# Five of 44 units of a tile copied out of PSUM by ScalarE and multiplied in SBUF by GpSimd

## The chip, the cores and the metric

The kernel runs on one core of one Trainium2 chip. The metric is the device time of one execution in microseconds (us), taken from the device and not from the host. Times are compared between runs on the same chip.

## What is computed

There are 4096 samples, each with 32 fields of 64 numbers. For every pair of fields i < j (496 pairs) a 64x64 matrix of its own projects field i, and the result is multiplied element by element with field j:

```python
v_i = feature_emb[:, idx_i, :]
v_j = feature_emb[:, idx_j, :]
proj = jnp.einsum('bpe,pfe->bpf', v_i, W)
return proj * v_j
```

All numbers are float32. The output is 4096 x 496 x 64, some 520 MB, against 33.6 MB of input and 8 MB of weights (the profile counts 41.94 MB read from HBM and 520.09 MB written).

## The kernel before

The samples are cut into 32 tiles of 128, one sample to a partition. The weights are loaded once and stay in SBUF (`w`). For each tile the same work is done:

- **Load.** ScalarE's queue issues one DMA of the tile's inputs (1 MB) into one of the two halves of `x_rows` (line 184). It is issued a tile ahead.
- **Turn.** TensorE transposes the inputs in two halves of eight 128x128 blocks into PSUM (line 211), and ScalarE copies each half to `x_turned` (line 189). The second half is turned before step 6, the first half of the next tile before step 18.
- **Multiply by W.** A tile has N = 22 steps of two units, an even and an odd one: unit 2p is an even field's stretch of pairs, unit 2p+1 an odd field's. TensorE writes a unit into one of four PSUM slots of 1024 columns (lines 248 and 256); step s takes slots `slots_of(s)`, and so a slot comes round every second step. `wait_for_slot` holds TensorE until the unit that had the slot is done.
- **Multiply by field j.** VectorE (DVE) takes the units in order. Each is one instruction (line 294; steps 20 and 21 have more) that reads the slot and `x_rows` and writes `stage` in SBUF. After each unit it raises `unit_done`.
- **Store.** The output row of a tile is cut into seven stores of 3776, 3264, 2752, 2240, 1728, 1216 and 896 KB. SyncE (SP) issues each on its one queue when `unit_done` has reached the last unit of that store (line 164). The last units are 7, 15, 23, 31, 35, 39 and 43. `stage` has six places; store 6 shares place 2 with store 2. Before DVE writes the first unit of a store, it waits for the DMA that last read that place (`stored`): store 6 of a tile (its first unit is 40) waits for store 2 of the same tile, and store 2 waits for store 6 of the tile before.

All engines run the 32 tiles by `over_tiles`: the first and the last by themselves and the other thirty in a hardware loop of two tiles.

What the units of the change are: unit 3 has 896 columns and belongs to store 0; unit 9 has 1024 and belongs to store 1; unit 19, 896, store 2; unit 27, 640, store 3; unit 33, 896, store 4. The units that stand behind them up to the last unit of their store are 4, 5, 6 (1024, 1024, 832 columns); 10 to 14 (704, 640, 1024, 1024, 576); 20, 21, 22 (512, 512, 832); 28, 29, 30 (512, 512, 576); and 34 alone (832). GpSimd (POOL) has no work inside the tiles: it only builds the identity matrix at the start.

Of the kernel before, what the change touches and what calls it, by code (L numbers as in the profile page):

```python
# [36 lines left out]
def plan_steps():  # L37
# [7 lines left out]
    for evens, odds in (((16,), (17,)), ((18,), (19,)), ((20,), (21,)), ((22,), (23,)), ((24, 26), (25, 27)),  # L45
# [5 lines left out]
STEPS = plan_steps()  # L51
N = len(STEPS)
UNITS = 2 * N
FIRST_STEP_OF_GROUP = [min(s for s in range(N) for side in STEPS[s] for p in side if p[0] // 2 == g)
                       for g in range(GROUPS)]

# [1 line left out]

TURN_SECOND_BEFORE = 6
TURN_NEXT_BEFORE = 18  # L60
assert TURN_SECOND_BEFORE < FIRST_STEP_OF_GROUP[GROUPS // 2] <= TURN_NEXT_BEFORE
assert (N + 2) % 2 == 0

# [35 lines left out]
def build(nc, x, wt, out):  # L99
    with ExitStack() as ctx:  # L100
# [3 lines left out]
        def sem(name):  # L104
            return ctx.enter_context(nc.semaphore(name))
# [14 lines left out]
        even_multiplied = sem("even_multiplied")  # L120
        odd_multiplied = sem("odd_multiplied")
        unit_done = sem("unit_done")
        stored = [sem(f"stored{place}") for place in range(PLACES)]

        block = ctx.enter_context(nc.Block())
# [32 lines left out]
        @block.sync  # L158
        def _(sp):
            def tile(t, buffer, first, last):  # L160
                for k in range(STORES):
                    sp.wait_ge(unit_done, t * UNITS + LAST_UNIT_OF_STORE[k] + 1)
                    a, n = STORE_START[k], STORE_COLS[k]
                    sp.dma_start(out[bass.ds(t * P, P), a:a + n], stage_of(k)).then_inc(stored[STORE_PLACE[k]], 16)

            for g in range(GROUPS):
                a, n = GROUP_START[g], GROUP_PAIRS[g] * EMBED
                sp.dma_start(w[:, a:a + n], wt[:, a:a + n]).then_inc(w_landed[g], 16)
            over_tiles(sp, tile)

            for place in range(PLACES):
                sp.wait_ge(stored[place], 16 * STORES_AT[place] * TILES)

        @block.gpsimd
        def _(pool):
# [2 lines left out]
            nc.gpsimd.affine_select(out=identity[:, :], in_=identity[:, :], compare_op=NOT_EQUAL, fill=1.0,  # L178
                                    base=0, pattern=[[-1, P]], channel_multiplier=1).then_inc(identity_ready, 1)

        @block.scalar
        def _(act):
            def load_x(t, buffer):
                act.dma_start(x_rows[:, buffer, :], x[bass.ds(t * P, P), :]).then_inc(x_landed[buffer], 16)

            def evacuate_turned(count, half, slot):
                act.wait_ge(half_turned, count)
                a = half * GROUPS // 2
                nc.scalar.activation(x_turned[:, a:a + GROUPS // 2, :],  # L189
                                     slot[:, :].rearrange("p (g b) -> p g b", b=P), COPY).then_inc(x_turned_ready, 1)  # L190

            def tile(t, buffer, first, last):
                if not last:
                    if not first:

                        act.wait_ge(unit_done, t * UNITS)
                    load_x(t + 1, 1 - buffer)
                evacuate_turned(2 * t + 2, 1, slots_of(SECOND_STEP)[0])
                if not last:
                    evacuate_turned(2 * t + 3, 0, slots_of(NEXT_STEP)[0])  # L200

            load_x(0, 0)
            evacuate_turned(1, 0, FIRST_TURN_SLOT)
            over_tiles(act, tile)

        @block.tensor
        def _(pe):
            def turn(buffer, half, slot):
                for n in range(GROUPS // 2):
                    g = half * GROUPS // 2 + n  # L210
                    last = nc.tensor.transpose(slot[:, n * P:(n + 1) * P],  # L211
                                               x_rows[:, buffer, g * P:(g + 1) * P], identity[:, :])
                last.then_inc(half_turned, 1)

            def wait_for_slot(t, s, half, first, last):


                before = s - 2
                if before == SECOND_STEP and half or before == NEXT_STEP and (half or last):
                    before -= 2  # L220
                if before == SECOND_STEP:
                    pe.wait_ge(x_turned_ready, 2 * t + 2)
                elif before == NEXT_STEP:
                    pe.wait_ge(x_turned_ready, 2 * t + 3)
                elif before >= 0:
                    p = before - (before > SECOND_STEP) - (before > NEXT_STEP)
                    pe.wait_ge(unit_done, t * UNITS + 2 * p + half + 1)
                elif not first:
                    pe.wait_ge(unit_done, (t - 1) * UNITS + 2 * (before + N) + half + 1)

            def multiply(t, buffer, p, first, last):
                s = step_of(p)
                even, odd = (pieces(side) for side in STEPS[p])
                even_slot, odd_slot = slots_of(s)
                if p == 0:
                    pe.wait_ge(x_turned_ready, 2 * t + 1)
                if p == FIRST_STEP_OF_GROUP[GROUPS // 2]:
                    pe.wait_ge(x_turned_ready, 2 * t + 2)
                if first:
                    for g in range(GROUPS):  # L240
                        if FIRST_STEP_OF_GROUP[g] == p:
                            pe.wait_ge(w_landed[g], 16)
                for n in range(max(len(even), len(odd))):
                    if n == 0:
                        wait_for_slot(t, s, 0, first, last)
                    if n < len(even):
                        i, col, wcol, cols = even[n]
                        done = nc.tensor.matmul(even_slot[:, col:col + cols], x_turned[0:EMBED, i // 2, :],  # L248
                                                w[0:EMBED, wcol:wcol + cols], start=True, stop=True)
                        if n == len(even) - 1:  # L250
                            done.then_inc(even_multiplied, 1)
                    if n == 0:
                        wait_for_slot(t, s, 1, first, last)
                    if n < len(odd):
                        i, col, wcol, cols = odd[n]
                        done = nc.tensor.matmul(odd_slot[:, col:col + cols], x_turned[EMBED:P, i // 2, :],  # L256
                                                w[EMBED:P, wcol:wcol + cols], start=True, stop=True)
                        if n == len(odd) - 1:
                            done.then_inc(odd_multiplied, 1)

            def tile(t, buffer, first, last):
                for p in range(N):
                    if p == TURN_SECOND_BEFORE:
                        wait_for_slot(t, SECOND_STEP, 0, first, last)
                        turn(buffer, 1, slots_of(SECOND_STEP)[0])
                    if p == TURN_NEXT_BEFORE and not last:
                        pe.wait_ge(x_landed[1 - buffer], x_landings(t + 1, 1 - buffer))
                        wait_for_slot(t, NEXT_STEP, 0, first, last)
                        turn(1 - buffer, 0, slots_of(NEXT_STEP)[0])
                    multiply(t, buffer, p, first, last)  # L270

            pe.wait_ge(identity_ready, 1)
            pe.wait_ge(x_landed[0], x_landings(0, 0))
            turn(0, 0, FIRST_TURN_SLOT)
            over_tiles(pe, tile)

        @block.vector
        def _(dve):
            def tile(t, buffer, first, last):
                dve.wait_ge(x_landed[buffer], x_landings(t, buffer))  # L280
                opened = set()
                for p in range(N):
                    for half in range(2):
                        multiplied = (even_multiplied, odd_multiplied)[half]
                        dve.wait_ge(multiplied, t * N + p + 1)
                        slot, col = slots_of(step_of(p))[half], 0
                        for i, j, pairs in STEPS[p][half]:
                            k, n = STORE_OF_FIELD[i], pairs * EMBED
                            if k not in opened:
                                opened.add(k)  # L290
                                if not first or STORE_PLACE[k] in STORE_PLACE[:k]:
                                    dve.wait_ge(stored[STORE_PLACE[k]], stores_before(t, k))
                            a = (first_pair(i) + j - i - 1) * EMBED - STORE_START[k]
                            done = nc.vector.tensor_tensor(stage_of(k)[:, a:a + n], slot[:, col:col + n],  # L294
                                                           x_rows[:, buffer, j * EMBED:j * EMBED + n], MULT)
                            col += n
                        done.then_inc(unit_done, 1)
# [24 lines left out]
```

## Time and profile before

| what | us |
|---|---|
| median of 3 runs (1347.3 to 1348.15) | 1347.57 |
| profiled execution, its own time | 1347.56 |
| its span, first to last instruction | 1345.7 |
| TensorE busy (modelled ends) | 1252.3 |
| DVE busy, 1504 instructions | 1181.2 |
| ScalarE busy | 66.8 |
| GpSimd busy | 0.7 |
| DMA, mean over the span | 418 GB/s |

The profile is one execution; its own time exceeds its span by 1.9 us and equals the median to 0.01 us. A busy time counts an engine's instructions and not those of its queue that issue DMAs. The DMA share is the mean busy share of 16 DMA engines, by the time their packets took. "Time to landing" runs from the issue of a DMA to the last of its packets on the last of the 16 engines. A wait is put down to what came last by the profile. KB are 1024 bytes and GB/s are 10^9 bytes.

### The profile page before, as it was taken

To read this page: it belongs to the slowest core of one execution; us is meant where nothing else is said; L and a number is where in the kernel's file an instruction comes from. 1 tells how busy PE (TensorE), PEld (TensorE's weight loads), DVE (VectorE), ACT (ScalarE), POOL (GpSimd) and SP (SyncE) were. 2 spreads that over 40 slices of the span, in tenths; PEclk is the share of its full clock that TensorE was granted. 3 is DMA by queue.
4 is the path that set the end of the run, shared out by engine and by line. 5 is a ranking of instruction groups with operands and counts; after the bars stand their busy time and mean duration, and the time that the engine had idled before them with its cause. 6 is when DMAs were issued, how large, how long until landed. Compare 5 with 4: busy or idle time off the path is not lost. (4 is left out here: it accounts for less than half of the span.)

```text
span 1345.7 us, 16145 instructions
## 1 busy us (share of the span) xinstructions
PE 1252.3 (93%) x5504; PEld 665.6 (49%) x5504; DVE 1181.2 (88%) x1504; ACT 66.8 (5%) x65; POOL 0.7 (0%) x6
## 2 busy tenths in 40 slices
PE   6999999999999999999999999999999999999995
PEld 3555445555444554545544555545455455455453
DVE  4989988899889899898998898988989888989886
ACT  0000000000000000000000000000000000000000
POOL 0000000000000000000000000000000000000000
PEclk9999999999999999999999999999999999999998
DMA  9999999999999999999999999999999999999999
GB/s 394 422 429 430 429 422 424 412 419 419 428 413 415 429 417 417 418 418 414 418 421 423 410 405 432 426 422 416 425 417 420 411 411 429 415 428 423 419 386 384
DMA packets 39177, 562.18 MB, mean 418 GB/s; under 512 B 4480, under 2 KB 4864, under 8 KB 10496
## 3 DMA queue, kind: packets, MB, share of 16 engines
q1 hardware_dynamic: 34560, 528.50, 93.8%
q10 hardware_dynamic: 4608, 33.56, 5.9%
q8 instruction: 6, 0.10, 0.0%
q14 instruction: 3, 0.02, 0.0%
HBM read 41.94 MB, written 520.09 MB: 418 GB/s over the span
## 5 line engine op out<-in xcount | busy, mean ns | idle before, releaser
L294 DVE TENSOR_TENSOR stage<-slot,x_rows 128x512 f32<-128x512 f32 (+15 forms) x1504 | 1181.2, 855 | 153.8 <-PE slot L248 129.9
L248 PE MATMUL slot<-w,x_turned 64*128 64x512 f32 (+5 forms) x2624 | 1046.7, 529 | 71.4 <-DVE stage L294 70.3
L256 PE MATMUL slot<-w,x_turned 64*128 64x512 f32 (+3 forms) x2368 | 955.0, 535 | 0.8
L256 PEld LDWEIGHTS slot<-w,x_turned 64*128 64x128 f32 x2368 | 395.5, 187 | 404.9 <-DVE stage L294 253.0
L248 PEld LDWEIGHTS slot<-w,x_turned 64*128 64x128 f32 x2624 | 421.2, 186 | 239.6 <-DVE stage L294 214.7
L189 ACT ACTIVATE x_turned<-slot 128x1024 f32<-128x1024 f32 x64 | 65.5, 1023 | 1239.2 <-PE slot L211 1239.2
L211 PE MATMUL slot<-identity,x_rows 128*128 128x128 f32 x512 | 70.8, 282 | 8.7 <-DMA x_rows<-x 8.7
L211 PEld LDWEIGHTS slot<-identity,x_rows 128*128 128x128 f32 x512 | 55.5, 142 | 22.8 <-issue 19.0
L189 ACT ACT_TABLE_LOAD x1 | 1.3, 1283 | 1.2 <-PEq L315 1.2
L178 POOL TENSOR_SCALAR_AFFINE_SELECT identity<-identity 128x128 f32<-128x128 f32 x1 | 0.3, 292 | 0.2 <-POOL identity L176 0.2
L176 POOL MEMSET identity<- 128x128 f32 x1 | 0.2, 204 | 0.3 <-POOLq L315 0.3
L315 POOL MEMSET const-bfloat16-1.0<- 128x1 bf16 x1 | 0.1, 102 | 0.0
L315 POOL MEMSET const-uint8-127<- 128x1 uint8 x1 | 0.1, 102 | 0.0
L315 POOL MEMSET const-float32-0.0<- 128x1 f32 x1 | 0.1, 98 | 0.2 <-issue 0.2
L315 POOL MEMSET const-float32-1.0<- 128x1 f32 x1 | 0.1, 98 | 0.0
## 6 DMA issues: line engine op xcount, KB each, us to landing
out<-stage SPq DMA_DIRECT2D x32, 3776.0 KB, 14.6
out<-stage SPq DMA_DIRECT2D x32, 3264.0 KB, 13.9
out<-stage SPq DMA_DIRECT2D x32, 2752.0 KB, 14.0
out<-stage SPq DMA_DIRECT2D x32, 2240.0 KB, 14.1
out<-stage SPq DMA_DIRECT2D x32, 1728.0 KB, 16.1
out<-stage SPq DMA_DIRECT2D x32, 1216.0 KB, 15.6
x_rows<-x ACTq DMA_DIRECT2D x32, 1024.0 KB, 10.4
out<-stage SPq DMA_DIRECT2D x32, 896.0 KB, 14.7
```

The source lines that it names most:

```text
L176: nc.gpsimd.memset(identity[:, :], 0.0).then_inc(identity_zeroed, 1)
L178: nc.gpsimd.affine_select(out=identity[:, :], in_=identity[:, :], compare_op=NOT_EQUAL, fill=1.0, base=0, pattern=[[-1, P]], channel_multi ...
L189: nc.scalar.activation(x_turned[:, a:a + GROUPS // 2, :], slot[:, :].rearrange("p (g b) -> p g b", b=P), COPY).then_inc(x_turned_ready, 1)
L211: last = nc.tensor.transpose(slot[:, n * P:(n + 1) * P], x_rows[:, buffer, g * P:(g + 1) * P], identity[:, :])
L248: done = nc.tensor.matmul(even_slot[:, col:col + cols], x_turned[0:EMBED, i // 2, :], w[0:EMBED, wcol:wcol + cols], start=True, stop=True)
L256: done = nc.tensor.matmul(odd_slot[:, col:col + cols], x_turned[EMBED:P, i // 2, :], w[EMBED:P, wcol:wcol + cols], start=True, stop=True)
L294: done = nc.vector.tensor_tensor(stage_of(k)[:, a:a + n], slot[:, col:col + n], x_rows[:, buffer, j * EMBED:j * EMBED + n], MULT)
L315: nc = bacc.Bacc("TRN2", target_bir_lowering=False, num_devices=1)
```

## The change

Five units of each tile (`COPIED`: 3, 9, 19, 27, 33) are taken from DVE. ScalarE copies the unit from its PSUM slot into its place in `stage`; GpSimd then multiplies that stretch of `stage` in place by field j. TensorE's wait for a copied unit's slot is now a wait for ScalarE's copy. DVE's count of done units leaves the copied ones out, and before DVE does the last unit of a store that holds a copied unit, it waits for GpSimd. So SP still waits for `unit_done` alone. ScalarE's work follows the steps now, and the load of the next tile's inputs is issued behind step 1 and not at the start of the tile.

```diff
+COPIED = [2 * p + 1 for p in (1, 4, 9, 13, 16)]
+DVE_UNITS = UNITS - len(COPIED)
...
+LOAD_X_BEHIND = 1
...
-                    sp.wait_ge(unit_done, t * UNITS + LAST_UNIT_OF_STORE[k] + 1)
+                    sp.wait_ge(unit_done, t * DVE_UNITS + dve_units_to(LAST_UNIT_OF_STORE[k]))
...
+            def tile(t, buffer, first, last):
+                for u in COPIED:
+                    (i, j, pairs), = STEPS[u // 2][u % 2]
+                    k, n = STORE_OF_FIELD[i], pairs * EMBED
+                    a = (first_pair(i) + j - i - 1) * EMBED - STORE_START[k]
+                    pool.wait_ge(unit_copied, t * len(COPIED) + copied_to(u))
+                    nc.gpsimd.tensor_tensor(stage_of(k)[:, a:a + n], stage_of(k)[:, a:a + n],
+                                            x_rows[:, buffer, j * EMBED:j * EMBED + n], MULT) \
+                        .then_inc(copied_multiplied, 1)
...
+            def copy_unit(t, u, first):
...
+                act.wait_ge(odd_multiplied, t * N + u // 2 + 1)
+                if not first or STORE_PLACE[k] in STORE_PLACE[:k]:
+                    act.wait_ge(stored[STORE_PLACE[k]], stores_before(t, k))
+                nc.scalar.activation(stage_of(k)[:, a:a + n], slots_of(step_of(u // 2))[u % 2][:, 0:n], COPY) \
+                    .then_inc(unit_copied, 1)
+
+            def tile(t, buffer, first, last):
+                for p in range(N):
+                    if p == TURN_SECOND_BEFORE:
+                        evacuate_turned(2 * t + 2, 1, slots_of(SECOND_STEP)[0])
+                    if p == TURN_NEXT_BEFORE and not last:
+                        evacuate_turned(2 * t + 3, 0, slots_of(NEXT_STEP)[0])
+                    for u in (2 * p, 2 * p + 1):
+                        if u in COPIED:
+                            copy_unit(t, u, first)
+                    if p == LOAD_X_BEHIND and not last:
+                        if not first:
+
+                            act.wait_ge(unit_done, t * DVE_UNITS)
+                            act.wait_ge(copied_multiplied, t * len(COPIED))
+                        load_x(t + 1, 1 - buffer)
...
+                    if 2 * p + half in COPIED:
+                        pe.wait_ge(unit_copied, t * len(COPIED) + copied_to(2 * p + half))
+                    else:
+                        pe.wait_ge(unit_done, t * DVE_UNITS + dve_units_to(2 * p + half))
...
+                        if 2 * p + half in COPIED:
+                            continue
                         multiplied = (even_multiplied, odd_multiplied)[half]
                         dve.wait_ge(multiplied, t * N + p + 1)
+                        if 2 * p + half in LAST_UNIT_OF_STORE:
+
+                            k = LAST_UNIT_OF_STORE.index(2 * p + half)
+                            if copied_to(2 * p + half) > (copied_to(LAST_UNIT_OF_STORE[k - 1]) if k else 0):
+                                dve.wait_ge(copied_multiplied, t * len(COPIED) + copied_to(2 * p + half))
```

## Rows read from the trace of the kernel before

**Rows 1.** The page's first part: busy time, share and instructions of each engine.
```profile
PE 1252.3 (93%) x5504; PEld 665.6 (49%) x5504; DVE 1181.2 (88%) x1504; ACT 66.8 (5%) x65; POOL 0.7 (0%) x6
```
**Rows 2.** The page's second part: DMA share in tenths and GB/s, 40 slices.
```profile
DMA  9999999999999999999999999999999999999999
GB/s 394 422 429 430 429 422 424 412 419 419 428 413 415 429 417 417 418 418 414 418 421 423 410 405 432 426 422 416 425 417 420 411 411 429 415 428 423 419 386 384
```
**Rows 3.** Stretches: length, busy times, PE clock, DMA share (last but one), GB/s (last).
```profile
42.00:84.00 42.00, 40.22 (x179) 21.26 (x179) 38.32 (x50) 2.05 (x2) 0.00 (x0) 1.00 1.00 429
...
420.00:630.00 210.00, 198.08 (x884) 104.94 (x883) 187.02 (x239) 10.23 (x10) 0.00 (x0) 1.00 1.01 420
...
1300.00:1312.00 12.00, 11.29 (x49) 5.62 (x45) 10.66 (x12) 1.02 (x1) 0.00 (x0) 1.00 0.80 337
```
**Rows 4.** The page's sixth part: DMA issues, count, KB each, median us to landing.
```profile
out<-stage SPq DMA_DIRECT2D x32, 3776.0 KB, 14.6
...
x_rows<-x ACTq DMA_DIRECT2D x32, 1024.0 KB, 10.4
out<-stage SPq DMA_DIRECT2D x32, 896.0 KB, 14.7
```
**Rows 5.** Waits of DVE: what for, us in total, times, longest.
```profile
DVE stage L294 <- PE slot L248: 129.9, 130, 15.7
DVE stage L294 <- DMA out<-stage: 17.6, 24, 1.3
```
**Rows 6.** Timeline of DVE: pieces whose start a store's landing released; [idle before].
```profile
134.77 2.41 DVE L294 TENSOR_TENSOR stage<-slot,x_rows 128x448 f32<-128x448 f32 x7 [0.45 <-DMA out<-stage]
176.68 2.41 DVE L294 TENSOR_TENSOR stage<-slot,x_rows 128x448 f32<-128x448 f32 x7 [1.34 <-DMA out<-stage]
...
631.08 2.41 DVE L294 TENSOR_TENSOR stage<-slot,x_rows 128x448 f32<-128x448 f32 x7 [0.75 <-DMA out<-stage]
713.71 2.41 DVE L294 TENSOR_TENSOR stage<-slot,x_rows 128x448 f32<-128x448 f32 x7 [0.45 <-DMA out<-stage]
...
1291.99 2.41 DVE L294 TENSOR_TENSOR stage<-slot,x_rows 128x448 f32<-128x448 f32 x7 [0.71 <-DMA out<-stage]
```
**Rows 7.** Timeline of ScalarE and its queue, 47 to 130 us.
```profile
47.84 1.02 ACT L189 ACTIVATE x_turned<-slot 128x1024 f32<-128x1024 f32 x1 [20.20 <-PE slot L211]
55.75 0.35 ACTq L184 DMA_DIRECT2D x_rows<-x  x1
...
88.44 1.02 ACT L189 ACTIVATE x_turned<-slot 128x1024 f32<-128x1024 f32 x1 [20.14 <-PE slot L211]
...
129.06 1.02 ACT L189 ACTIVATE x_turned<-slot 128x1024 f32<-128x1024 f32 x1 [20.14 <-PE slot L211]
```
**Rows 8.** Groups by line and shape: busy us, mean ns of one, idle before.
```profile
L294 DVE TENSOR_TENSOR stage<-slot,x_rows 128x1024 f32<-128x1024 f32 x256 | 301.5, 1219 | 85.7 <-PE slot L248 84.2 <-issue 0.8 <-PE slot L256 0.8
L294 DVE TENSOR_TENSOR stage<-slot,x_rows 128x512 f32<-128x512 f32 x352 | 226.6, 682 | 0.0
...
L294 DVE TENSOR_TENSOR stage<-slot,x_rows 128x896 f32<-128x896 f32 x96 | 103.8, 1082 | 0.0
L294 DVE TENSOR_TENSOR stage<-slot,x_rows 128x832 f32<-128x832 f32 x96 | 97.9, 1019 | 1.1
...
L294 DVE TENSOR_TENSOR stage<-slot,x_rows 128x704 f32<-128x704 f32 x96 | 85.5, 890 | 40.5 <-PE slot L248 39.4
L294 DVE TENSOR_TENSOR stage<-slot,x_rows 128x640 f32<-128x640 f32 x96 | 78.5, 818 | 0.0
...
L294 DVE TENSOR_TENSOR stage<-slot,x_rows 128x576 f32<-128x576 f32 x96 | 72.1, 752 | 2.0
...
L189 ACT ACTIVATE x_turned<-slot 128x1024 f32<-128x1024 f32 x64 | 65.5, 1023 | 1239.2 <-PE slot L211 1239.2
...
L178 POOL TENSOR_SCALAR_AFFINE_SELECT identity<-identity 128x128 f32<-128x128 f32 x1 | 0.3, 292 | 0.2 <-POOL identity L176 0.2
L176 POOL MEMSET identity<- 128x128 f32 x1 | 0.2, 204 | 0.3 <-POOLq L315 0.3
```

More of the change, by code:

```diff
@@ L53, with dve_units_to, copied_to @@
 UNITS = 2 * N
+COPIED = [2 * p + 1 for p in (1, 4, 9, 13, 16)]
+DVE_UNITS = UNITS - len(COPIED)
+def dve_units_to(u):
+    return sum(v not in COPIED for v in range(u + 1))
+def copied_to(u):
+    return sum(v in COPIED for v in range(u + 1))
 FIRST_STEP_OF_GROUP = [min(s for s in range(N) for side in STEPS[s] for p in side if p[0] // 2 == g)
@@ L122, in build @@
         unit_done = sem("unit_done")
+        unit_copied = sem("unit_copied")
+        copied_multiplied = sem("copied_multiplied")
         stored = [sem(f"stored{place}") for place in range(PLACES)]
@@ L179, in _ @@
                                     base=0, pattern=[[-1, P]], channel_multiplier=1).then_inc(identity_ready, 1)
+            def tile(t, buffer, first, last):
[7 more added lines that the diff above has]
+                        .then_inc(copied_multiplied, 1)
+            over_tiles(pool, tile)
         @block.scalar
@@ L190, in evacuate_turned @@
                                      slot[:, :].rearrange("p (g b) -> p g b", b=P), COPY).then_inc(x_turned_ready, 1)
-            def tile(t, buffer, first, last):
[L193 to L200, printed above, removed]
+            def copy_unit(t, u, first):
+                (i, j, pairs), = STEPS[u // 2][u % 2]
+                k, n = STORE_OF_FIELD[i], pairs * EMBED
+                a = (first_pair(i) + j - i - 1) * EMBED - STORE_START[k]
+                act.wait_ge(odd_multiplied, t * N + u // 2 + 1)
[3 more added lines that the diff above has]
+                    .then_inc(unit_copied, 1)
+            def tile(t, buffer, first, last):
+                for p in range(N):
[11 more added lines that the diff above has]
+                        load_x(t + 1, 1 - buffer)
             load_x(0, 0)
@@ L226, in wait_for_slot @@
                     p = before - (before > SECOND_STEP) - (before > NEXT_STEP)
-                    pe.wait_ge(unit_done, t * UNITS + 2 * p + half + 1)
+                    if 2 * p + half in COPIED:
+                        pe.wait_ge(unit_copied, t * len(COPIED) + copied_to(2 * p + half))
+                    else:
+                        pe.wait_ge(unit_done, t * DVE_UNITS + dve_units_to(2 * p + half))
                 elif not first:
-                    pe.wait_ge(unit_done, (t - 1) * UNITS + 2 * (before + N) + half + 1)
+                    pe.wait_ge(unit_done, (t - 1) * DVE_UNITS + dve_units_to(2 * (before + N) + half))
             def multiply(t, buffer, p, first, last):
```

## Prediction

> **What bounds the kernel now.** I read the busy shares first. TensorE shows 93% and DVE 88% [rows 1], which looks like two engines near their limit; but a share is a mean, and TensorE's ends are modelled. The DMA line stands at nine tenths or more in all 40 slices, at 384 to 432 GB/s [rows 2], and by stretches its share is 1.00 and 1.01 [rows 3]. So a second candidate is the transfers, and the question is which of the two sets the pace of a tile.
>
> Three views answer it. First, the time to landing. A store of 896 KB lands 14.7 us after its issue, one of 3776 KB after 14.6 us [rows 4]. At the 420 GB/s of the long stretch [rows 3] 896 KB (0.92 MB) need 2.2 us. So a store stands behind some 12 us of older stores: there is always a backlog. Second, the waits of DVE: 17.6 us in 24 of 32 tiles for a store's landing [rows 5], which looks like nothing. But the timeline says what this wait does. It is the wait for place 2 of `stage`: unit 40 opens store 6 there and needs store 2 of the same tile landed. The release comes at a fixed beat: from 134.77 to 1291.99 us, 28 tiles, it is 1157.2 / 28 = 41.33 us a tile [rows 6]. Between 631.08 and 713.71 lie two tiles, and the one between had no such wait: compute had lost time by itself there, and the landings were in time. Still the two take 82.63 us, 41.32 each [rows 6]. What compute loses is not lost to the kernel, and what it gains is taken back by the wait: the landings run to a beat of their own. Third, the pace of compute when nothing holds it. In the early tiles, before the first of those waits, ScalarE's copies of the turned inputs come at 47.84, 88.44 and 129.06 us [rows 7]: 40.6 us a tile. So compute needs 40.6 and the transfers 41.3; the small 0.7 us that DVE waits [rows 6] is this difference. A tile moves 16,896 KB (seven stores and the load, 17.30 MB), and 17.30 MB in 41.3 us are 419 GB/s, which is the rate of the span [rows 2].
>
> So the transfers are the bound, with compute 0.7 us a tile behind them. The kernel is balanced, which is why both look full.
>
> **What the change removes.** Per tile DVE loses three products of 128x896, one of 128x1024 and one of 128x640: 3 x 1.082 + 1.219 + 0.818 = 5.28 us [rows 8], 169 us over 32 tiles, of 1181.2 [rows 1].
>
> **What it adds on ScalarE.** Five copies out of PSUM. The row is 1.023 us for 128x1024 of the same kind, PSUM to SBUF [rows 8]. Scaled by columns an 896 copy is 0.90 us, and at most the unscaled 1.02; I take 0.91, and 0.65 for 640. The sum is 3 x 0.91 + 1.02 + 0.65 = 4.4 us a tile on an engine that is 5% busy [rows 1]. What is queued behind a copy's waits on ScalarE are the copies of the turned inputs and the load. The turned copies come at steps 6 and 18, a step and more behind the nearest copied unit; no copy is late for them. A copy also waits until its place in `stage` is stored, as DVE does for the units ahead of it, so it brings no later release than DVE's own.
>
> **What it adds on GpSimd.** Five products. No row has this operation. The nearest are GpSimd's own: a fill of 128x128 at 204 ns and a select that reads and writes 128x128 at 292 ns [rows 8], 1.59 and 2.28 ns a column with the start-up cost inside. A product reads two inputs, so the upper end is twice the select, 4.56 ns a column (an estimate from that row). I take the select, 2.28, to which the product in place is nearest: 2.04 us for 896 columns, 2.33 for 1024, 1.46 for 640. The Trainium skill speaks against this move: "GPSIMD Engine Reference", section "Engine selection", advises VectorE and not GpSimd for an elementwise product, about twice as slow there, and the section "Performance versus the Vector engine" has 4497 ns for 2048 float32 columns. By that figure 896 columns would be an estimated 1.97 us, the sum below would stay, and no run here shows it.
>
> **What it adds on DVE: the wait before the last unit of five stores.** The copied unit is ready a copy and a product after TensorE; meanwhile DVE does the units in between. Cover and need at 2.28 ns [rows 8]:
> - unit 3: cover 1.219 + 1.219 + 1.019 = 3.46, need 0.91 + 2.04 = 2.95: no wait.
> - unit 9: cover 0.890 + 0.818 + 1.219 + 1.219 + 0.752 = 4.90, need 1.02 + 2.33 = 3.35: none.
> - unit 19: cover 0.682 + 0.682 + 1.019 = 2.38, need 2.95: 0.57.
> - unit 27: cover 0.682 + 0.682 + 0.752 = 2.12, need 0.65 + 1.46 = 2.11: none.
> - unit 33: cover 1.019, need 2.95: 1.93.
>
> The sum is 2.5 us a tile; at 1.59 ns it is 1.3 (unit 33 alone), at 4.56 ns it is 10.4 (1.54 + 0.79 + 2.62 + 1.45 + 3.98). Behind the waiting DVE stand the last unit of the store, the store, and the slot that TensorE wants next. A copied unit's slot comes free by ScalarE and is not queued behind DVE, so TensorE isn't held there longer. DVE may now meet a slot that isn't full yet; the gaps seen at turned inputs are 1.2 to 1.4 us but TensorE's other gaps are small. I take 0 to 1 us for it.
>
> So compute unheld goes from 40.6 to 40.6 - 5.3 + 2.5 = 37.8 us a tile (36.6 to 45.7 with the bounds, the 1 us not counted).
>
> **What is moved.** The load of the next inputs is issued behind the copy of unit 3, some 4 to 5 us later in the tile. Now it goes out at 55.75 and its turned half is copied at 88.44 [rows 7], 32.7 us later, with 10.4 us to landing [rows 4]: over 20 us of slack, so the shift costs nothing there. It does fall beside other stores; that is a rival below. SP's queue has no new wait: it waits for DVE's count as before, and the copied unit is inside that.
>
> **The sum.** Transfers 41.3 us a tile, before and after: the same bytes, the same packets. Compute 37.8 is under that. The 5.3 us that DVE gains go into its wait for landings: store 6's wait for store 2 (and store 2's for store 6) grows from 0.7 to 3 to 4 us a tile. At the start the stores already queue behind the weights' loads, and the first slices run at 394 and 422 GB/s [rows 2], so an earlier first store gains nothing. At the end the last tile has a hole: between 1300 and 1312 us the DMA share is 0.80 [rows 3], 2.4 us. Earlier stores could close it, between 0 and 2.4 us; I take 0.3, since the beat of landings ran through this tile as well [rows 6] and the slowest of the 16 engines sets it. So 1345.7 - 0.3 us of span and 1.9 us outside it: 1347.3 us. The profiled execution's own time, 1347.56, stands at the median of the runs (1347.57).
>
> **Rivals.**
> 1. *The transfers get quicker* (faster). They ran at 429 GB/s between 42 and 84 us [rows 3], when no wait held DVE and the stores followed the beat of compute. If it was the placing of load and stores that gave this rate, and the change restores it, a tile would take 17.30 MB / 429 GB/s = 40.3 us: 1.0 us less over 31 tiles, 1316 us; a tenth of that is already past the bound of what can be told. Against it: the landings kept 41.3 in all tiles from 134.77 us on, those with a late compute among them [rows 6], and the high rate may be nothing but the share of engines that later run dry. The Trainium skill gives about 425 GB/s for a core that streams alone ("HBM Reference", section "Specifications (TRN2)"). By it 562 MB would be an estimated 1323 us; the trace shows 418 over the span.
> 2. *GpSimd becomes the bound* (slower). The price that decides is the product's. Compute reaches 41.3 us when DVE's waits reach 6.0 us; with the covers above (units 3, 9, 19, 27, 33) that is at about 3.5 ns a column, 3.1 us for 128x896. At the upper end, 4.56, compute takes 45.7 us a tile and the kernel 1345.7 + 31 x 4.4 + 1.9 = 1484 us. A DVE slowed by GpSimd at the same memory would count the same way: from 3.5 us a tile on. For it speaks only that no row shows a product on GpSimd; against it the 3.5 us of slack.
> 3. *The moved load collides with a larger store* (slower). One landing came late by 0.6 us, at 176.68: 41.91 us behind the one before, with the longest wait [rows 6]. If every tile paid that, 31 x 0.6 = 19 us: 1366. Against it: the same bytes are behind each other in any order, and the backlog hides a late packet.
> 4. *DVE was the bound after all* (faster): 37.8 us a tile, 1345.7 - 31 x 3.5 + 1.9 = 1239. The beat of 41.3 speaks against it.
>
> **How the numbers follow.** The forecast, no change, has 0.80, and its own range is 1345 to 1350. Rival 1 has 0.10, rival 2 0.06, rival 3 0.03, rival 4 0.01. A change of 0.2% (2.7 us) is about what a measurement of this kernel can tell from none. Faster: 0.10 + 0.01 = 0.11; same 0.80; slower 0.06 + 0.03 = 0.09. The range reaches a little into rivals 1 and 3, 1342 to 1352.
>
> **What would show it.** Right: DVE busy falls to about 1012 us, ScalarE rises to about 207, GpSimd to about 317 (32 x 9.9); DVE's wait for landings rises from 17.6 to 90 to 130 us; its releases stay 41.3 us apart; GB/s stays at 418. Wrong in the pace of transfers: the same waits, but a beat under 41.2 or over 41.4. Wrong in the price of GpSimd: the 128x896 product over 3.1 us, waits of DVE for GpSimd of 6 us a tile, DMA share under 1.

## The result, and the profile after

The changed kernel takes 1353.5 us (median of 6 runs, 1352.71 to 1354.7) against 1347.55 us before (6 runs, 1347.3 to 1348.15). The ratio is 1.0044, with a 95% interval of 1.0035 to 1.0054: it is slower by 6 us, where no change was forecast. Its profiled execution took 1353.03 us, with a span of 1351.2.

The page's first part (it answers to [rows 1]), and behind it the waits of DVE, what for, us in total, times, longest (they answer to [rows 5]):

```profile
PE 1232.9 (91%) x5504; PEld 693.8 (51%) x5504; DVE 1040.4 (77%) x1344; ACT 210.2 (16%) x225; POOL 326.0 (24%) x166
```

```profile
DVE stage L352 <- PE slot L299: 214.6, 293, 15.0
DVE stage L352 <- DMA out<-stage: 53.6, 28, 3.3
DVE stage L352 <- POOL stage L206: 23.6, 32, 0.8
```

The work did move: DVE is busy 141 us less than in [rows 1], ScalarE 143 and GpSimd 325 us more. DVE now waits 53.6 us for landings in 28 waits, where [rows 5] has 17.6 us in 24 waits, and 23.6 us for GpSimd.

The new operations, by line and shape (busy us, mean ns of one, idle before):

```profile
L206 POOL TENSOR_TENSOR stage<-stage,x_rows 128x896 f32<-128x896 f32 x96 | 200.3, 2086 | 776.9 <-ACT stage L230 776.9
...
L230 ACT ACTIVATE stage<-slot 128x896 f32<-128x896 f32 x96 | 88.1, 917 | 721.6 <-PE slot L307 721.6
...
L206 POOL TENSOR_TENSOR stage<-stage,x_rows 128x1024 f32<-128x1024 f32 x32 | 75.6, 2362 | 119.5 <-ACT stage L230 119.5
...
L206 POOL TENSOR_TENSOR stage<-stage,x_rows 128x640 f32<-128x640 f32 x32 | 49.4, 1544 | 107.8 <-ACT stage L230 107.8
```

The timeline of DVE at the pieces that a store's landing released; these answer to [rows 6]:

```profile
134.81 2.41 DVE L352 TENSOR_TENSOR stage<-slot,x_rows 128x448 f32<-128x448 f32 x7 [2.95 <-DMA out<-stage]
...
632.75 2.41 DVE L352 TENSOR_TENSOR stage<-slot,x_rows 128x448 f32<-128x448 f32 x7 [0.44 <-DMA out<-stage]
674.18 2.41 DVE L352 TENSOR_TENSOR stage<-slot,x_rows 128x448 f32<-128x448 f32 x7 [2.95 <-DMA out<-stage]
...
1297.53 2.41 DVE L352 TENSOR_TENSOR stage<-slot,x_rows 128x448 f32<-128x448 f32 x7 [1.55 <-DMA out<-stage]
```

This is the view to learn from. From 632.75 to 674.18 compute took 41.43 - 2.95 = 38.5 us and then stood and waited. It has become 2 us a tile faster than in [rows 7], and still waits for landings in the end. But the landings no longer come every 41.33 us: from 134.81 to 1297.53 us, 28 tiles, they come every 41.53. The beat is 0.20 us longer, and 31 tiles of that are 6 us: the whole result. So the transfers are the bound as forecast, and it is their beat that changed, with the same bytes to move.

To see where in a tile the beat grew, I took from the records of the DMA packets the landing of the last packet of each store, and the time from the landing of one store to that of the next. That is what the last of the 16 engines needs for one store and whatever it does in between. The trace doesn't name the engine of a packet, but in the kernel before the last 8 rows of a store land 3.8 to 5.9 us behind the other 120 (medians), so one engine is well behind the rest. The mean over tiles 3 to 29, in us:

```
kernel                       store 0     1     2     3     4     5     6    beat
before                         9.19   7.99  6.76  5.52  5.73  3.96  2.17  41.31
after                          9.17   8.03  6.75  5.44  4.26  4.23  3.64  41.51
e1_load_at_tile_start          9.21   8.04  6.75  5.45  5.77  3.96  2.21  41.38
e2_before_late_load            9.13   7.98  6.76  5.51  4.24  5.17  2.69  41.48
e4_load_behind_step5          11.15   8.72  6.75  5.42  4.23  3.00  2.25  41.51
e5_before_gpsimd_beside        9.20   8.01  6.78  5.52  5.72  3.97  2.18  41.38
e9_before_40_fills             9.18   7.99  6.77  5.52  5.83  3.96  2.18  41.42
e10_before_160_fills           9.17   7.99  6.76  5.52  5.96  4.02  2.18  41.60
e11_before_18_half_products    9.23   8.03  6.79  5.51  5.74  3.96  2.18  41.45
```

Without a load beside them, the stores 4, 5 and 6 take some 4.2, 3.0 and 2.2 us (store 4 after and in e2 and e4, store 5 in e4, store 6 before). What is above that is the load of the next inputs, which shares the engines. Before, it lay beside stores 4 and 5: 5.73 + 3.96 - 7.2 = 2.5 us. After, it lies beside 5 and 6: 4.23 + 3.64 - 5.2 = 2.7 us. Most of the difference shows in the load's own packets: 128 of them on 16 engines are eight for each on the mean, and one took 309 ns on the mean before and in e1, 323 after and 326 in e2 (most still 309, a few up to 1.3 us), which is 0.11 to 0.13 us more for eight. The queue of ScalarE shows why the load moved; it is issued at 633.67 us before and at 638.53 after, behind the copy of unit 3. The two traces don't run in step, so the shift is better read from the landing of the store 2 that comes before: on the mean of tiles 4 to 29 the issue comes 3.2 us behind it in the kernel before and 7.7 us in the changed one:

```profile
633.67 0.37 ACTq L184 DMA_DIRECT2D x_rows<-x  x1
```

```profile
638.22 0.92 ACT L230 ACTIVATE stage<-slot 128x896 f32<-128x896 f32 x1 [10.70 <-PE slot L307]
638.53 0.34 ACTq L215 DMA_DIRECT2D x_rows<-x  x1
```

### The profile page after: what moved, and what is told of

It is laid out like the page before. It is cut to its first block and busy times, and to the rows that moved or that the text cites. A ratio compares the mean times of both kernels' runs of the same rounds, so it can differ in the third digit from the quotient of the medians.

```text
span 1351.2 us, 16981 instructions
## 1 busy us (share of the span) xinstructions
PE 1232.9 (91%) x5504; PEld 693.8 (51%) x5504; DVE 1040.4 (77%) x1344; ACT 210.2 (16%) x225; POOL 326.0 (24%) x166
## 3 DMA queue, kind: packets, MB, share of 16 engines
q10 hardware_dynamic: 4608, 33.56, 6.1%
## 5 line engine op out<-in xcount | busy, mean ns | idle before, releaser
L352 DVE TENSOR_TENSOR stage<-slot,x_rows 128x512 f32<-128x512 f32 (+9 forms) x1344 | 1040.4, 831 | 299.3 <-PE slot L299 214.6
L299 PE MATMUL slot<-w,x_turned 64*128 64x512 f32 (+5 forms) x2624 | 1064.1, 541 | 77.6 <-DVE stage L352 72.3
L307 PE MATMUL slot<-w,x_turned 64*128 64x512 f32 (+3 forms) x2368 | 975.3, 549 | 18.9 <-DVE stage L352 18.3
L299 PEld LDWEIGHTS slot<-w,x_turned 64*128 64x128 f32 x2624 | 445.0, 193 | 296.0 <-DVE stage L352 216.9
L307 PEld LDWEIGHTS slot<-w,x_turned 64*128 64x128 f32 x2368 | 409.4, 193 | 323.5 <-DVE stage L352 193.2
L206 POOL TENSOR_TENSOR stage<-stage,x_rows 128x896 f32<-128x896 f32 (+2 forms) x160 | 325.3, 2033 | 1004.2 <-ACT stage L230 1004.2
L230 ACT ACTIVATE stage<-slot 128x896 f32<-128x896 f32 (+2 forms) x160 | 143.4, 896 | 1027.2 <-PE slot L307 1027.2
```

The costliest lines, as they stand in the source:

```text
L206: nc.gpsimd.tensor_tensor(stage_of(k)[:, a:a + n], stage_of(k)[:, a:a + n], x_rows[:, buffer, j * EMBED:j * EMBED + n], MULT) \
L230: nc.scalar.activation(stage_of(k)[:, a:a + n], slots_of(step_of(u // 2))[u % 2][:, 0:n], COPY) \
```

## The experiments

Theory A: the moved load costs the last engine more. Theory B: GpSimd's or ScalarE's traffic in SBUF slows the transfers. Theory C: the faster, uneven compute does.

**e1: the load back at the start of the tile.** The rest of the change stays.

```diff
             def tile(t, buffer, first, last):
+                if not last:
+                    if not first:
+                        act.wait_ge(unit_done, t * DVE_UNITS)
+                        act.wait_ge(copied_multiplied, t * len(COPIED))
+                    load_x(t + 1, 1 - buffer)
                 for p in range(N):
...
-                    if p == LOAD_X_BEHIND and not last:
...
-                        load_x(t + 1, 1 - buffer)
```

> The changed kernel, with one part undone: the load of the next tile's inputs is issued at the start of the tile again, as in the kernel before, ahead of the copies. Theory A (the moved load falls beside other stores and costs the slowest DMA engine 0.2 us a tile more): 1347.5 us, within 1 us of the kernel before. Theory B (GpSimd's products in SBUF, or ScalarE's writes, slow the transfers): 1353.5 us, as the changed kernel. Theory C (the faster, more uneven compute upsets the stores whatever the load does): 1353 or so too.

Measured: 1350.05 us, 1.0018 of before (1.0009 to 1.0027). The load gives back 3.5 of the 6 us, and 2.3 stay: neither A alone nor B or C alone. The landings, first and last of 28 tiles, 41.40 us apart:

```profile
134.94 2.41 DVE L351 TENSOR_TENSOR stage<-slot,x_rows 128x448 f32<-128x448 f32 x7 [1.58 <-DMA out<-stage]
...
1294.12 2.41 DVE L351 TENSOR_TENSOR stage<-slot,x_rows 128x448 f32<-128x448 f32 x7 [0.21 <-DMA out<-stage]
```

**e2: the kernel before with the late load alone.**

```diff
+                    act.wait_ge(odd_multiplied, t * N + 2)
                     load_x(t + 1, 1 - buffer)
```

> The kernel before, with one part of the change alone: ScalarE waits for the odd unit of step 1 before it issues the load, so that the load goes out 4 to 5 us later in the tile; no copies, no GpSimd work. Theory A: slower by 4 to 6 us, 1352 to 1354. Theories B and C: 1347.5, as the kernel before.

Measured: 1352.75 us, 1.0040 (1.0026 to 1.0053), 5.0 us slower. One wait on ScalarE's queue, with no new arithmetic, gives most of the result; theory A as expected. Its 5.0 us are more than the 3.5 that e1 gives back, so what the load costs and what the rest costs don't simply add. The landings are 1161.76 / 28 = 41.49 us apart:

```profile
134.94 2.41 DVE L295 TENSOR_TENSOR stage<-slot,x_rows 128x448 f32<-128x448 f32 x7 [0.22 <-DMA out<-stage]
...
1296.70 2.41 DVE L295 TENSOR_TENSOR stage<-slot,x_rows 128x448 f32<-128x448 f32 x7 [0.92 <-DMA out<-stage]
```

**e3: the changed kernel without GpSimd's products.**

```diff
...
-            over_tiles(pool, tile)
...
-                                dve.wait_ge(copied_multiplied, t * len(COPIED) + copied_to(2 * p + half))
+                                dve.wait_ge(unit_copied, t * len(COPIED) + copied_to(2 * p + half))
```

> The changed kernel without GpSimd's products: the five units of each tile are copied by ScalarE and stored without being multiplied by field j, and the last unit of a store waits for the copies. Theory A: as the changed kernel, 1353 (1351 to 1355), since the load stays late. Theory B: 1347.5, the products being gone. Theory C: 1353 or more, compute being faster still.

Measured: 1355.13 us (1352.69 to 1355.84), 1.0052 (1.0038 to 1.0065). Taking the products away brings nothing back while the load is late. This is against B for the larger part of the 6 us. It can't tell A from C.

**e4: the load later still, behind step 5.**

```diff
-LOAD_X_BEHIND = 1
+LOAD_X_BEHIND = 5
```

> The changed kernel with the load issued behind step 5 instead of step 1, some 8 us later still, when store 0 of the tile has been issued. Theory A: the time depends on what the load falls beside; with the queue full again of the stores 0 and 1 the cost should go back towards that of the kernel before, 1347 to 1350, and it should not be 1353.5 again. Theories B and C: 1353.5, whatever the place.

Measured: 1355.04 us, 1.0056 (1.0042 to 1.0070). A miss: I expected the cost to fall once the load stood among full queues again, and it didn't. The load goes out 13.5 us behind the landing of store 2, which is 5.8 us later than in the changed kernel and not 8, and the queue is full as I wanted it: 3968 KB of issued stores haven't landed at that time, against 3472 in e1, 1791 in e2 and 1579 in the changed kernel (means of tiles 4 to 29). In the table the load now lies beside stores 0 and 1, 11.15 + 8.72 against 9.21 + 8.04 in e1: 2.6 us, as against 2.5 in e1 for the same load. So the place matters and the place at the start of the tile is the best of the three, but what makes one place dearer than another isn't a queue run dry: the engine that lands last also had its next store issued at least 0.5 us before it was through with the one before, in tiles 3 to 29 of every run. The other engines do run out of work: in the changed kernel 112 of the 128 rows of store 6 have landed 1.2 us before the next store 0 is issued, in e2 1.6 us before, in e4 0.2 us and in e1 1.3 us behind it. Whether that slows the last one isn't shown. The load's packets took 309 ns in e4, as before, so the longer packets seen after and in e2 aren't the reason here.

**e5 and e6: what are the 2.3 us that stay in e1?** e5 is the kernel before with nine GpSimd products a tile that nothing needs; e6 is e1 without GpSimd's products.

```diff
+BUSY_BEHIND = [2, 6, 10, 14, 18, 22, 26, 30, 34]
+BUSY_COLS = 512
...
+                for u in BUSY_BEHIND:
+                    pool.wait_ge(unit_done, t * UNITS + u + 1)
+                    pool.wait_ge(spare_done, t * len(BUSY_BEHIND) + BUSY_BEHIND.index(u))
+                    nc.gpsimd.tensor_tensor(spare[:, :], w[:, 0:BUSY_COLS], w[:, BUSY_COLS:2 * BUSY_COLS],
+                                            MULT).then_inc(spare_done, 1)
```

> The kernel before with unrelated GpSimd work beside it: nine products of 128x512 a tile from the weights into a spare stretch of SBUF (4608 columns against the change's 4352), spread over the tile; nothing waits for them. The load stays where it was. Theory B' (the 2.3 us that stay when the load is put back are GpSimd's traffic in SBUF): 1349.5 to 1350.5. Theory C' (they come of the faster compute, which hands the stores over unevenly and with a deeper queue): 1347.6, as the kernel before.

Measured: 1349.89 us, 1.0015 (1.0006 to 1.0024). GpSimd work that nobody waits for costs 2.15 us.

e6's edit is that of e1 and of e3 together.

> The changed kernel with the load back at the start of the tile and without GpSimd's products: the five units of each tile are copied by ScalarE and stored without being multiplied by field j. Theory B': 1347.6, the products being gone. Theory C': 1350 or more, compute being faster still.

Measured: 1349.14 us, 1.0010 (1.0001 to 1.0019). Between the two expectations: 0.9 us less than e1, with overlapping intervals, so by itself inconclusive. It is a partial blow to B' and to C'. What goes nearly in step in e1, e5 and e6 is the number of instructions that the profile counts: 16,145 before, then 495 more in e6, 836 in e1, 877 in e5, and 1.4, 2.3 and 2.15 us more. That made theory D: what costs is the instruction, not the bytes.

**e9, e10, e11: bytes or instructions.** The kernel before, with GpSimd instructions that touch almost nothing (e9, e10), and with the bytes of e5 in twice the instructions (e11).

```diff
+FILLS = 40
...
+                pool.wait_ge(unit_done, t * UNITS + 1)
+                if not first:
+                    pool.wait_ge(spare_done, t)
+                nc.gpsimd.tensor_tensor(spare[:, 0:1], w[:, 0:1], w[:, 1:2], MULT)
+                for n in range(1, FILLS):
+                    done = nc.gpsimd.memset(spare[:, n:n + 1], 0.0)
+                done.then_inc(spare_done, 1)
```

> The kernel before with 40 GpSimd instructions a tile that touch almost no memory (one product and 39 fills of one column each, in a spare stretch), all behind the first unit of the tile; nothing waits for them. Theory B' (GpSimd's traffic in SBUF costs the transfers): 40 columns are nothing against 4608, so 1347.7. Theory D (what costs is the number of instructions: the beat of landings rose by 0.075, 0.072 and 0.050 us a tile where the profile counts 877, 836 and 495 instructions more, 2.7 to 3.2 ns for each): 1300 more, 3.5 to 4.2 us: 1351 to 1352.

> The same with 160 GpSimd instructions a tile, 159 of them fills of one column. Theory B': 1347.7 to 1348. Theory D: some 5150 more instructions at 2.7 to 3.2 ns: 14 to 16 us, 1361 to 1364.

```diff
-BUSY_BEHIND = [2, 6, 10, 14, 18, 22, 26, 30, 34]
-BUSY_COLS = 512
+BUSY_BEHIND = list(range(2, 38, 2))
+BUSY_COLS = 256
```

> The kernel before with unrelated GpSimd products beside it again, the same 4608 columns a tile from the weights into a spare stretch, but as 18 products of 128x256 and not 9 of 128x512. Theory B': the same traffic, so the same 1349.9 as with nine. Theory D: twice the instructions, about 1700 more than in the kernel before: 1352 to 1353.

Measured: e9 1350.9 us, 1.0025 (1.0016 to 1.0035); e10 1356.63, 1.0068 (1.0054 to 1.0081); e11 1352.05, 1.0035 (1.0023 to 1.0048). Fills of one column, 99 ns each, slow a kernel that doesn't wait for them. The group of e9 by line, with busy us and mean ns:

```profile
L191 POOL MEMSET spare<- 128x1 f32 x1248 | 43.3, 99 | 0.0
```

B' is out: it wanted no change in e9 and e10, and the same in e11 as in e5. D holds in sign and, e1 and e5 aside, in order. The first lines of the pages of the kernel before, e5, e9 and e11:

```profile
span 1345.7 us, 16145 instructions
```

```profile
span 1348.0 us, 17022 instructions
```

```profile
span 1348.9 us, 17518 instructions
```

```profile
span 1349.9 us, 17868 instructions
```

Per instruction that the profile counts more:

```
kernel  instructions more   us more   ns per instruction
e6               495           1.4          2.8
e1               836           2.3          2.8
e5               877           2.15         2.5
e9              1373           3.4          2.5
e11             1723           4.6          2.6
e10             5213           9.1          1.8
```

The count takes in what GpSimd's sequencer executes, most of it arithmetic. The products and fills alone are 288 in e5, 1280 in e9 and 576 in e11; by these the price would be 7.5, 2.7 and 7.9 ns, and only by the whole count is it alike. e10 came short of its 14 to 16 us: the price is not constant at that dose. e3 doesn't fit D either: it has 341 instructions fewer than the changed kernel, and by D some 0.9 us less, which is what e6 has against e1; but its packets give a beat of 41.52 us, as after. With the late load these 341 don't show.

In the table of stores, e9 and e10 grow at store 4, by 0.10 and 0.23 us; 31 of the 40 fills of a tile, and 147 of the 160, start while the last engine is at that store. In e11, whose products are spread over the tile, stores 0, 1 and 2 grow by 0.04, 0.04 and 0.03 us, and 13 of its 18 products start there; in e5 the growth is 0.01 to 0.02 us each, which is at the limit of the table. This speaks for a cost that falls on the last engine at the time at which the instructions run.

Is it the loading of the instructions? The DMA queue that loads instructions, with its packets and MB, in the kernel before, in e9 and in e10:

```profile
q14 instruction: 3, 0.02, 0.0%
```

```profile
q14 instruction: 4, 0.03, 0.0%
```

```profile
q14 instruction: 78, 0.64, 0.1%
```

In e9 the trace has four such packets where the kernel before has three, and still 3.4 us are gone. So the loading that the trace shows doesn't explain e9. Why an executed instruction costs the transfers time remains open. One possibility is the writing of the profiler's own records, one for each instruction counted; these runs can't exclude it, since every timed run comes with a span and a clock from a profile.

**e7 and e8: another split of the load.** They ask whether the beat is one engine's. The 40.4 us of the second expectation are eight packets of each store and of the load at their most common durations before (1119, 968, 818, 667, 516, 366, 272 and 309 ns), 40.35 us: about 1 us less than the beat. The load goes in 120 and 8 rows, in the kernel before (e7) and in e1 (e8).

```diff
-                act.dma_start(x_rows[:, buffer, :], x[bass.ds(t * P, P), :]).then_inc(x_landed[buffer], 16)
+                act.dma_start(x_rows[0:120, buffer, :], x[bass.ds(t * P, 120), :]).then_inc(x_landed[buffer], 16)
+                act.dma_start(x_rows[120:P, buffer, :], x[bass.ds(t * P + 120, 8), :]).then_inc(x_landed[buffer], 16)
```

> The kernel before with the load in two DMAs, 120 rows and 8 rows, so that it spreads over other engines than 128 rows do. If one DMA engine sets the beat of 41.3 us a tile and it is the one that the 120 rows leave out, its work falls by the 2.5 us that the load costs it, and the beat falls to what compute needs, 40.6: 1347.6 - 31 x 0.7 = 1326 (1324 to 1332). If all engines are equally full, or the slow one is another: 1347 to 1352.

> The changed kernel with the load at the start of the tile and in two DMAs of 120 and 8 rows. If the engine left out is the slow one, compute (some 38 us a tile) is no longer next; the other engines are, at about 40.4 us a tile for the same bytes: 1318 to 1326, under the same split in the kernel before. Otherwise 1350 to 1353.

Measured: e7 1377.51 us, 1.0222 (1.0208 to 1.0236); e8 1379.24, 1.0233 (1.0219 to 1.0247). A miss, and on the far side. In e7 the first stretch of the span moves 296 GB/s instead of 394 [rows 2] and the first of these landings comes 9 us later than in [rows 6]; and from 143.87 to 1321.27 us, 28 tiles, the landings are 42.05 us apart:

```profile
GB/s 296 429 425 419 424 420 406 416 414 418 410 394 410 426 405 413 391 404 431 423 403 408 407 413 425 419 392 412 416 426 399 414 420 396 414 424 419 398 391 385
```

```profile
143.87 2.41 DVE L295 TENSOR_TENSOR stage<-slot,x_rows 128x448 f32<-128x448 f32 x7 [0.19 <-DMA out<-stage]
...
1321.27 2.41 DVE L295 TENSOR_TENSOR stage<-slot,x_rows 128x448 f32<-128x448 f32 x7 [0.42 <-DMA out<-stage]
```

The split makes the beat 0.7 us a tile longer. If it relieves the engine that sets the beat, it makes another one dearer still; the trace doesn't tell which. It does show that the way in which a 1 MB load, 6% of a tile's bytes, is cut into rows has its price whatever compute does: the table's method gives 42.04 us in e7 and 42.07 in e8.

## Why the prediction was wrong

**What bounds the kernel: right.** The beat of landings sets the time in every run here: 41.33 us before, 41.40 in e1, 41.53 after, 42.05 in e7, and the times follow it (e7 loses some more at its start). The 5.3 us taken from DVE brought nothing.

**The price of the added work: right.** GpSimd's products took 2.09, 2.36 and 1.54 us, forecast 2.04, 2.33 and 1.46. ScalarE's copy of 896 columns took 0.917, forecast 0.91. Compute unheld took 38.5 us a tile, forecast 37.8. Rival 2, GpSimd as the bound, is out: DVE waits for it 32 times, 0.74 us each, once a tile. I had put 1.93 at unit 33 and 0.57 at unit 19. The measured wait is the one for unit 33, and unit 19 has none: the cover left out the even unit of the same step. At 663.04 us the copy of unit 33 starts, and DVE has just started on unit 32 (663.00).

**DVE's wait for landings: half as long.** It is 53.6 us, forecast 90 to 130. DVE's wait for TensorE grew by 85 us against [rows 5] instead, and the granted clock of TensorE over the span fell from 0.992 to 0.959. The two belong together. Around the landing at 674.18 us TensorE stood still for 3.49 us; from 676.6 to 679.1 its pieces of 512 columns then took 1.06 us, against 0.59 ahead of the wait, and the granted clock was 0.83 from 674 to 678 us and 0.74 from 678 to 682, part of it at the lower level of 1.2 GHz, with 1.00 on either side. So compute gives back some of what it gained, by an estimate from the two clocks some 45 us over the span (0.033 of 1351), a good part of what the wait falls short by. The result doesn't depend on it, since compute doesn't set the beat. DVE's busy time fell to 1040 us and not to 1012: its instructions overlap in the records when they run back to back, so that their durations sum to more than the busy time (1344 of 831 ns on the mean are 1117 us).

**"The same bytes, the same packets": the step that failed.** The sum took the transfers at 41.3 us a tile before and after, as a constant of the bytes. It is not one. Two things lengthened it. First, the step "What is moved" called the shift of the load free, because its data are needed more than 20 us later. That judged the load by who waits for it, and the price is paid by the transfers that it shares the engines with: e2 shows 5.0 us for the shift alone, and e1 gives back 3.5. Rival 3 came nearest, at a chance of 0.03. It had the place of the load, but as a collision with a larger store, and the load moved beside smaller ones (stores 5 and 6 for 4 and 5); its price of 0.6 us a tile, from one late landing, is 0.11 to 0.16. Against it I had written that the bytes are behind each other in any order, and that is what e2 refutes. Second, no step put a price on the added instructions beyond their own engines. The change has 836 more in the trace; e5, e9 and e11 put 2.5 to 2.6 ns on each, 2.1 to 2.2 us, and e1, with the load in its old place, has 2.3. How the 6 us divide depends on which part is taken first: 2.3 for the rest and then 3.5 for the load by e1, or 5.0 for the load and then 0.9 for the rest by e2. That both parts cost time is shown; why the place of the load matters, and how instructions reach the transfers, is not.

**The range.** The forecast's own 1345 to 1350 is the 2.7 us of the measurement on either side of it, with nothing for a change of the beat, and the wider 1342 to 1352 reaches only "a little" into rivals 1 and 3. The moved load was given too small a chance. The sign of being wrong that the prediction named, a beat over 41.4 us, is the one that came. A bound that is busy all the time leaves no cover here: 0.2 us put on a tile is paid in each of them.

The Trainium skill, "SBUF — State Buffer", section "SBUF: two separate sides", says that engines and DMA have separate ports and cannot contend with each other. GpSimd's work does slow the transfers here (e5 2.15 us, e9 3.4 us), but not by the bytes that it moves in SBUF: e5 and e11 have the same 4608 columns a tile and cost 2.15 and 4.6 us. So the runs don't speak against what the page says of the ports, and none of them shows by what path the slowing comes.

## What to carry to other kernels

When DMA is busy all the time, look for the beat at which landings come and see whether compute's own ups and downs move it. If they don't, taking work from an engine is worth nothing, and things that look free can have a price, as here the place of a small load among the stores and the extra instructions. Move a DMA only after asking which transfers it will then stand beside, not only who needs its data.

## What the runs showed of the hardware

- 40 GpSimd instructions a tile that touch one column each, and that nothing waits for, made a DMA-bound kernel 3.4 us slower (1.0025, 1.0016 to 1.0035); 160 a tile, 9.1 us. What links them to the DMA engine is open.
- A load of 1 MB costs the engine that lands last 2.5 to 2.7 us of a 41.3 us tile, by what it lies beside, with packets of the same size (8 KB). Why one place is dearer is open too: in e4 the queue was the fullest, 3968 KB, and the load still cost 2.6.
- The engine that lands last lands stores at its own beat, 41.3 us a tile before, with or without a wait of compute for it [rows 6]. The last 8 rows of a store come 3.8 to 5.9 us behind the other 120.
- TensorE, after it had stood still for 3.5 us, took 1.06 us for pieces of 512 columns that took 0.59 ahead of that, at a granted clock of 0.74 to 0.83. Over the span the granted clock is 0.959 after and 0.992 before.
